# The last pair's turned masks: the odd heads' on TensorE instead of VectorE

### What does this kernel compute?

```python
q = (x @ Wq + bq).reshape(b, n, H, HD)      # k and v likewise; H = 8, HD = 32
scores = jnp.einsum('bqhd,bkhd->bhqk', q, k) / jnp.sqrt(jnp.float32(HD))
scores = scores + (1.0 - adj)[None, None, :, :] * -1000000000.0
attn = jax.nn.softmax(scores, axis=-1)
out = jnp.einsum('bhqk,bkhd->bqhd', attn, v).reshape(b, n, d)
return out @ Wo + bo
x = _layernorm(x + attention(x))
```

### Which lines change?

In the last pair the masks of the heads 1, 3, 5 and 7 of both batches are added by TensorE: the mask is split into a high and a low part (in the tiles of the weight `u3`, no longer wanted), and each half of the turned scores' bank gets identity times high part and identity times low part ahead of the scores' own matmul. `expT` of these heads reads the bank instead of VectorE's sum. The lists of the last pair of all engines are in another order; the other pairs' lists are as they were.

```diff
 TENSOR_FINAL = in_order("""
...
-    score:13+1 wl:20 v:21 score:14+1 w:21 wl:21 score:15+1 tri:00+1 score:16+1 t:20 t:21 mix:03+1
-    mix:07+1 score:17+1 vv:10+1 tr:10+1 x1:00 x1:10 k:00 k:10 st:10+1 st:11+1 q:00 q:10 st:12+1 st:13+1
-    o:00+1 st:14+1 st:15+1 ol:00+1 st:16+1 st:17+1 tri:10+1 score:00 score:01 mix:13+1 score:02 score:10
-    score:11 score:03 score:12 score:13 score:04 score:05 mix:17+1 score:06 score:07 score:14 score:15
-    score:16 tr:00 score:17 vv:00 tr:10 o:10+1 ol:10+1 tri:00 st:00 st:01 st:02 st:03 st:10 tri:10 st:11
-    st:04 st:05 st:12 st:13 st:06 st:14 mix:03 st:15 st:07 st:16 vv:10 st:17 mix:07 mix:13 mix:17 o:00
-    ol:00 o:10 ol:10
+    score:12+1 wl:20 v:21 score:13+1 w:21 wl:21 score:14+1 t:20 score:15+1 t:21 tri:00+1 score:16+1
+    mix:03+1 mix:07+1 score:17+1 vv:10+1 x1:00 tr:10+1 x1:10 k:00 k:10 q:00 st:10+1 st:11+1 st:12+1
+    st:13+1 q:10 st:14+1 o:00+1 st:15+1 ol:00+1 st:16+1 st:17+1 tri:10+1 score:00 score:01 score:02
+    score:03 score:04 mix:13+1 score:05 score:06 score:10 score:11 score:07 score:12 score:13 tr:00
+    mix:17+1 score:14 score:15 score:16 score:17 vv:00 tr:10 o:10+1 ol:10+1 st:00 st:01 tri:00 st:02
+    vv:10 st:03 tri:10 st:10 st:04 st:11 st:05 st:12 st:06 st:13 st:14 st:07 mix:03 st:15 mix:07 st:16
+    st:17 o:00 ol:00 mix:13 mix:17 o:10 ol:10
 """)
 SCALAR_FINAL = in_order("""
...
-    exp2:05 exp:13 exp2:13 exp:14 exp2:14 rows_hi:00 exp:15 exp2:15 exp:06 exp2:06 exp:07 oT_hi:10+1
-    rows_hi:10 exp2:07 exp:16 exp2:16 rows:00 exp:17 exp2:17 expT:00 expT:01 rows:10 expT:02 expT:10
-    expT:11 expT:03 expT:12 expT:04 expT:13 expT:05 expT:14 expT:06 expT:07 expT:15 expT:16 expT:17
-    oT_hi:00 oT_hi:10
+    exp2:11 exp:12 rows_hi:00 exp2:12 exp:13 exp2:13 exp:14 exp2:14 exp:15 exp2:15 exp:06 exp2:06
+    oT_hi:10+1 exp:07 rows_hi:10 exp2:07 exp:16 exp2:16 exp:17 expT:00 rows:00 expT:01 exp2:17 expT:02
+    expT:03 rows:10 expT:10 expT:11 expT:04 expT:05 expT:12 expT:06 expT:13 expT:07 expT:14 expT:15
+    oT_hi:00 expT:16 expT:17 oT_hi:10
 """)
 VECTOR_FINAL = in_order("""
...
-    mask2:13+1 m:20 mask:14+1 rcp:00+1 h_new:20 mask2:14+1 mask:15+1 m:21 h_new:21 mask2:15+1 mask:16+1
-    y1:20 mask2:16+1 mask:17+1 mask2:17+1 norm1:20 vb:10+1 rows_lo:10+1 x1T_lo:00 x1T_lo:10 norm2:10+2
...
-    rows_lo:10 rcp:00 y2:10+1 tmask:00 tmask:01 rcp:10 tmask:02 tmask:03 tmask:10 tmask:11 tmask:04
-    tmask:12 tmask:13 tmask:05 tmask:14 tmask:06 tmask:07 tmask:15 tmask:16 vb:10 tmask:17 oT:00
-    norm2:10+1 oT_lo:00 oT:10 oT_lo:10 y2:00 y2:10 norm2:00 norm2:10
+    mask:12+1 mask2:12+1 m:20 mask:13+1 h_new:20 mask2:13+1 mask:14+1 m:21 h_new:21 rcp:00+1 mask2:14+1
+    mask:15+1 y1:20 mask2:15+1 mask:16+1 mask2:16+1 norm1:20 mask:17+1 vb:10+1 mask2:17+1 x1T_lo:00
...
+    oT:10+1 mask2:17 oT_lo:10+1 rows_lo:10 rcp:00 tmask:00 y2:10+1 rcp:10 tmask:02 vb:00 tmask:10
+    tmask:04 tmask:12 tmask:06 norm2:10+1 vb:10 tmask:14 oT:00 oT_lo:00 tmask:16 y2:00 oT:10 oT_lo:10
+    norm2:00 y2:10 norm2:10
 """)
 DMA_FINAL = in_order("""
...
-    inv:00+1 mx:10+1 store:10+2 k_sh:00 k_sh:01 q_sh:00 k_sh:10 q_sh:10 k_st:00 q_st:00 q_sh:01 k_st:10
-    q_st:10 k_sh:11 q_sh:11 k_st:01 q_st:01 k_st:11 q_st:11 inv:10+1 store:00+1 mx:00 mx:10 inv:00
-    inv:10 store:10+1 store:00 store:10
+    inv:00+1 store:10+2 mx:10+1 k_sh:00 k_sh:01 q_sh:00 q_sh:01 k_sh:10 k_st:00 k_st:01 q_st:00 q_sh:10
+    q_st:01 q_sh:11 k_sh:11 k_st:10 q_st:10 k_st:11 q_st:11 inv:10+1 mx:00 mx:10 store:00+1 inv:00
+    inv:10 store:10+1 store:00 store:10
 """)
...
+MASKED_BY_TENSOR = (1, 3, 5, 7)
...
+        def on_tensor(j, h):
+            return last_pair(j) and h in MASKED_BY_TENSOR
...
                     if h >= 2:
-                        wait_ge(pe, L.flip_masked, at(HEADS, h - 2))
+                        if on_tensor(j, h - 2):
+                            wait_ge(pe, L.probsT_made, at(HEADS, h - 2))
+                        else:
+                            wait_ge(pe, L.flip_masked, flips_masked(j, at, h - 2))
+                    if on_tensor(j, h):
+                        pe.wait_ge(unit_made, 1)
+                        pe.wait_ge(maskT_lo_made, 1)
+                        for n in range(C):
+                            for part in w_s["u3"]:
+                                nc.tensor.matmul(L.flip_bank_of(h)[:, n * N:(n + 1) * N],
+                                                 w_s["adjT"][0][:, 0, 0:P], part[:, n, :],
+                                                 start=(n == 0 and part is w_s["u3"][0]), stop=False,
+                                                 skip_group_check=True)
                     queries, keys = L.query(h), L.key(h)
                     for n in range(C):
                         last = nc.tensor.matmul(L.flip_bank_of(h)[:, n * N:(n + 1) * N],
                                                 keys[:, n * P:(n + 1) * P], queries,
-                                                start=True, stop=True)
+                                                start=not on_tensor(j, h), stop=True, skip_group_check=True)
...
                 if name == "expT":
-                    act.wait_ge(L.flip_masked, head)
+                    if on_tensor(j, h):
+                        act.wait_ge(L.flipped, head)
+                        flipped = L.flip_bank_of(h)[:]
+                    else:
+                        wait_ge(act, L.flip_masked, flips_masked(j, at, h))
+                        flipped = L.neg_flipped[:, h % 2].rearrange("p c n -> p (c n)")
...
+                if name == "maskT_hi":
+                    act.wait_ge(u_prod, nth(j, G, G - 1))
+                    act.wait_ge(mask_made, 1)
+                    copy(flat(w_s["u3"][0]), flat(maskT), maskT_hi_made)
+                if name == "unit":
+                    act.wait_ge(a_prod, nth(j, G, G - 1))
+                    copy(w_s["adjT"][0][:, 0, 0:P], ident[:], unit_made)
...
+                if name == "maskT_lo":
+                    dve.wait_ge(maskT_hi_made, 1)
+                    rest(flat(w_s["u3"][1]), flat(maskT), flat(w_s["u3"][0]), maskT_lo_made)
```

More of the change, by code:

```diff
@@ L88 @@
 TENSOR_FINAL = in_order("""
[L89 to L93, removed]
@@ L94 @@
-    score:07+1 rl:11 z:10 tr:00+1 v:10 vv:00+1 z:11 w:10 x1:10+1 wl:10 st:00+1 st:01+1 v:11 w:11 st:02+1
-    wl:11 k:10+1 st:03+1 st:04+1 o:10+2 ol:10+2 t:10 t:11 st:05+1 q:10+1 u:20 a:20 ul:20 st:06+1 st:07+1
-    a:21 u:21 ul:21 r:20 rl:20 r:21 rl:21 z:20 z:21 score:10+1 score:11+1 v:20 score:12+1 w:20
-    score:13+1 wl:20 v:21 score:14+1 w:21 wl:21 score:15+1 tri:00+1 score:16+1 t:20 t:21 mix:03+1
-    mix:07+1 score:17+1 vv:10+1 tr:10+1 x1:00 x1:10 k:00 k:10 st:10+1 st:11+1 q:00 q:10 st:12+1 st:13+1
@@ L99 @@
-    o:00+1 st:14+1 st:15+1 ol:00+1 st:16+1 st:17+1 tri:10+1 score:00 score:01 mix:13+1 score:02 score:10
-    score:11 score:03 score:12 score:13 score:04 score:05 mix:17+1 score:06 score:07 score:14 score:15
-    score:16 tr:00 score:17 vv:00 tr:10 o:10+1 ol:10+1 tri:00 st:00 st:01 st:02 st:03 st:10 tri:10 st:11
-    st:04 st:05 st:12 st:13 st:06 st:14 mix:03 st:15 st:07 st:16 vv:10 st:17 mix:07 mix:13 mix:17 o:00
-    ol:00 o:10 ol:10
+    w:20+1 wl:20+1 mix:07+2 score:14+2 z:21+1 score:15+2 w:21+1 wl:21+1 score:16+2 u:00 score:17+2 ul:00
@@ new lines @@
+    t:20+1 t:21+1 u:01 ul:01 tr:10+2 vv:10+2 o:00+2 a:00 a:01 x1:00+1 ol:00+2 r:00 st:10+2 st:11+2
+    k:00+1 st:12+2 r:01 st:13+2 rl:00 rl:01 q:00+1 st:14+2 st:15+2 v:00 st:16+2 st:17+2 z:00 w:00
+    tri:10+2 wl:00 z:01 v:01 w:01 wl:01 mix:13+2 mix:17+2 t:00 score:00+1 t:01 score:01+1 u:10
+    score:02+1 u:11 score:03+1 a:10 a:11 score:04+1 ul:10 ul:11 r:10 rl:10 score:05+1 r:11 rl:11
+    score:06+1 score:07+1 z:10 v:10 vv:00+1 tr:00+1 w:10 x1:10+1 v:11 wl:10 k:10+1 z:11 st:00+1 st:01+1
+    w:11 wl:11 st:02+1 q:10+1 o:10+2 st:03+1 t:10 t:11 u:20 ol:10+2 st:04+1 u:21 a:20 st:05+1 a:21
@@ new lines @@
+    st:06+1 ul:20 ul:21 st:07+1 r:20 r:21 rl:20 rl:21 v:20 score:10+1 z:20 score:11+1 z:21 w:20
+    score:12+1 wl:20 v:21 score:13+1 w:21 wl:21 score:14+1 t:20 score:15+1 t:21 tri:00+1 score:16+1
+    mix:03+1 mix:07+1 score:17+1 vv:10+1 x1:00 tr:10+1 x1:10 k:00 k:10 q:00 st:10+1 st:11+1 st:12+1
+    st:13+1 q:10 st:14+1 o:00+1 st:15+1 ol:00+1 st:16+1 st:17+1 tri:10+1 score:00 score:01 score:02
+    score:03 score:04 mix:13+1 score:05 score:06 score:10 score:11 score:07 score:12 score:13 tr:00
@@ L104 @@
+    mix:17+1 score:14 score:15 score:16 score:17 vv:00 tr:10 o:10+1 ol:10+1 st:00 st:01 tri:00 st:02
+    vv:10 st:03 tri:10 st:10 st:04 st:11 st:05 st:12 st:06 st:13 st:14 st:07 mix:03 st:15 mix:07 st:16
+    st:17 o:00 ol:00 mix:13 mix:17 o:10 ol:10
 """)
 SCALAR_FINAL = in_order("""
-    exp2:12+2 exp:13+2 cand:20+1 exp2:13+2 z_tanh:21+1 exp:14+2 exp2:14+2 cand:21+1 exp:15+2 exp2:15+2
-    exp:16+2 exp2:16+2 exp:17+2 oT_hi:00+2 rows_hi:10+2 exp2:17+2 a_hi:00 a_hi:01 x1T_hi:00+1 expT:10+2
-    k_hi:00+1 expT:11+2 r_tanh:00 expT:12+2 expT:13+2 q_hi:00+1 r_tanh:01 z_tanh:00 rh_hi:00 rh_hi:01
```

(84 more changed lines are left out.)

### What does the profiler show before the change?

One profiled execution on the slowest core, in us unless ns is written; L12 is line 12 of the kernel. 1 busy time (PEld: TensorE's weight loads), 2 busy tenths in 40 slices (PEclk: granted clock), 3 DMA queues, 4 the chain that ended last, 5 costly groups with the idle time before them and its releaser, 6 DMA issues.

```text
span 1342.8 us, 27611 instructions
## 1 busy us (share of the span) xinstructions
PE 1287.5 (96%) x8256; PEld 1079.0 (80%) x8256; DVE 1043.8 (78%) x2699; ACT 905.5 (67%) x2219; POOL 412.0 (31%) x391
## 2 busy tenths in 40 slices
PE   6989999999999999999999999999999999999976
PEld 5768878888888888888888888888888888888754
DVE  5457868878787887878778887887878778777877
ACT  4447667676667767667775767767666776777665
POOL 2232432233233322432243233322432243224301
PEclk9999999999999999999999999999999999999968
DMA  5023343453323444243453224444242454323474
GB/s 163 19 47 75 26 87 61 64 95 50 61 49 67 89 63 78 34 83 57 63 95 60 55 46 78 76 63 89 31 76 56 63 94 63 59 44 49 63 120 42
DMA packets 98979, 88.96 MB, mean 66 GB/s; under 512 B 12652, under 2 KB 98924, under 8 KB 98936
## 3 DMA queue, kind: packets, MB, share of 16 engines
q1 hardware_dynamic: 98936, 88.43, 38.5%
HBM read 20.72 MB, written 8.39 MB: 22 GB/s over the span
## 4 chain that ended last, share of the span: by engine, by line
PE 61%; SPq 12%; issue 7%; DMA 5%; POOL 3%; DVE 3%; ACT 3%; POOLq 0%; DVEq 0%; ACTq 0%
PE gate_bank L564 39%; SPq L486 6%; PE score_bank L564 6%; SPq L533 6%; DMA q_stack<-qT_lo 4%; PE score_bank L689 4%; PE mix_bank L736 3%; PE gate_bank L634 2%; PE mix_bank L564 2%; PE flip_bank L721 1%; PE score_bank L721 1%; DVE x L1022 1%; PE score_bank L651 1%; POOL kept L1156 1%; POOL rstd L1161 1%
## 5 line engine op out<-in xcount | busy, mean ns | idle before, releaser
L1145 POOL TENSOR_TENSOR rhT_lo<-rhT,rhT_hi 128x512 fp32r<-128x512 f32 x96 | 123.2, 1298 | 639.9 <-ACT rhT_hi L768 639.8
L853 ACT ACTIVATE stage<-stage,stat 128x256 f32<-128x256 f32 x496 | 246.6, 500 | 52.4 <-DVE stat L1063 52.0
L1063 DVE CUSTOM_DVE_ANT_0 stage<-score_bank,mask 128x256 f32<-128x256 f32 x496 | 189.0, 420 | 68.7 <-PE score_bank L689 60.0
L564 PE MATMUL gate_bank<-aT_hi,w_hi 128*128 128x512 f32 x576 | 230.4, 400 | 2.0 <-DVE w_lo L920 1.7
L564 PE MATMUL gate_bank<-aT_hi,w_lo 128*128 128x512 f32 x576 | 227.7, 395 | 0.0
L564 PE MATMUL gate_bank<-aT_lo,w_hi 128*128 128x512 f32 x576 | 178.2, 395 | 0.0
L867 ACT ACTIVATE probsT<-stage 128x512 f32<-128x512 f32 x248 | 150.3, 624 | 18.8 <-DVE stage L1076 18.7
L564 PEld LDWEIGHTS gate_bank<-aT_hi,w_hi 128*128 128x128 f32 x576 | 108.3, 188 | 23.5 <-issue 2.1
L564 PEld LDWEIGHTS gate_bank<-aT_lo,w_hi 128*128 128x128 f32 x576 | 107.0, 188 | 24.5
L564 PEld LDWEIGHTS gate_bank<-aT_hi,w_lo 128*128 128x128 f32 x576 | 108.5, 188 | 20.5
L689 PEld LDWEIGHTS score_bank<-k_stack,q_stack 96*128 96x128 f32 x496 | 82.3, 192 | 39.0 <-DMA q_stack<-qT_lo 17.1
(11 more groups left out here) (204 smaller groups left out, 3343.0 us busy)
## 6 DMA issues: line engine op xcount, KB each, us to landing
k_stack<-kT_hi SPq DMA_DIRECT2D x124, 128.0 KB, 3.7
q_stack<-qT_hi SPq DMA_DIRECT2D x124, 128.0 KB, 3.3
xT_in<-xT SPq DMA_DIRECT2D x32, 256.0 KB, 3.8
x_in<-x SPq DMA_DIRECT2D x32, 256.0 KB, 4.1
out<-y SPq DMA_DIRECT2D x32, 256.0 KB, 3.5
k_stack<-kT_lo SPq DMA_DIRECT2D x62, 128.0 KB, 4.0
q_stack<-qT_lo SPq DMA_DIRECT2D x62, 128.0 KB, 3.9
stage<-inverse_rows SPq DMA_DIRECT2D x248, 32.0 KB, 4.4
```

Of the source, the lines that this page charges most:

```text
L564: last = nc.tensor.matmul(psum, left_at(left[l], c), right_at(right[r], c), start=(start and n == 0), stop=(stop and n == wanted[-1]), ski ...
L853: nc.scalar.activation(L.neg_scores[:, h % 2, n, :], L.neg_scores[:, h % 2, n, :], ACT.Exp, scale=-1.0, bias=L.stat[b][:, n, 0, h:h + 1], ...
L1063: nc.vector.tensor_tensor_reduce(out=L.neg_scores[:, h % 2, n, :], in0=L.score_bank[h % 2][:, n * N:(n + 1) * N], in1=mask[:, n, :], scale ...
L1145: nc.gpsimd.tensor_tensor(rhT_lo[:, c, :], rhT[:, c, :], rhT_hi[:, c, :].bitcast(f32), ALU.subtract).then_inc(rh_lo_made, 1)
```

### How long did it take before?

| what | value |
|---|---|
| median of three runs | 1342.0 us |
| the profiled execution, its span | 1344.55 us, 1342.8 us |
| PE busy | 1287.5 us (96%) |
| DVE busy | 1043.8 us (78%) |
| ACT busy | 905.5 us (67%) |
| `mask` L1063, one of 496 | 420 ns |
| `tmask` L1076, one of 248 | 685 to 686 ns |
| `expT` L867, one of 248 | 624 ns |

### Did it help?

The kernel needs nearly the same time, 0.22% more.

The change takes 1346.3 us (median of 20 runs, 1344.37 to 1350.31) against 1343.54 us before (20 runs, 1340.61 to 1346.3): a ratio of 1.0022, with a 95% interval of 1.0015 to 1.003. By the medians it is slower by 2.8 us.

The account below looks back on a forecast made before the run. The prediction took transfers issued one after the other on SyncE to bound the last pair's end. Its terms, -0.8 - 0.5 - 2 + 1 = -2.3 us, gave 1339.7 us, between 1334.5 and 1345.0.

Parts of the forecast that it names:

- The end hangs on the transfers, and VectorE's saving is off the path: Last pair's end: serial SyncE transfers set it; the 5.5 us of spared VectorE additions give at most what transfers leave.
- Batch 0's second stacks sooner, so fewer holes among masks and exponentials, 2 us: Last pair's scores: batch 0's second stacks issued six transfers sooner, masks and exponentials with fewer holes, estimated gain 2 us.
- Queries of batch 0 ahead of two turned heads, 0.5 us: Last pair's new order: batch 0's queries stand ahead of two turned heads, a gain of some 0.5 us.
- A store between tops and inverses, plus 1 us: Last pair's transfers: a store of up to 1.50 us moves between tops and inverses, a loss of 1 us.
- `y1` 0.8 us earlier: Last pair's new order: sums into y1 stand two masks earlier, 0.42 us each, gaining about 0.8 us.
- The other side: Turned scores: TensorE's 32 matmuls (3.8 us) push the last mix past the landing, about 3.5 us later, 1345.5; slower: 0.22.

### Why was the prediction wrong?

The prediction said 1339.7 us, 2.3 us less than the 1342.0 us that three runs had given before; the kernel took 1346.3 us, 2.8 us more than the 1343.54 us of 20 runs (ratio 1.0022, 1.0015 to 1.003). So 1.5 us of the miss are the base, and the rest the change.

**The main cause.** Before and after, VectorE's last multiplication waits for eight small transfers that spread batch 1's inverse sums; SyncE issues them behind batch 0's eight. The change's lists make them 2 us later. Counted from the last `y1` sum (the last step of the gated layer, which all lists share), they are issued after 52.4 us in the trace before and 54.5 us in the trace after, and the end moves from 74.2 to 76.3 us. Two things make up nearly all of the 2.03 us: the tops, batch 1's row maxima, are issued 0.80 us later, and from the tops to batch 0's spreading it takes 1.13 us more, since ScalarE copies batch 0's inverse sums only behind its first turned exponential. Eight traces agree on the lists: with those of before 51.5, 52.3 and 52.4 us, with the change's (masks on either engine, with or without the added matmuls, or with the inverses moved ahead) 53.5 to 54.5 us; with the change's beginning and the end of before, 52.7 us. The 5.5 us that VectorE is spared lie beside this path: in 1320 to 1330 us it was busy 6.2 us rather than 9.0 and then idled 1.88 us for the landing.

TensorE's clock has a share too. From the multiplication that waits for the landing to the end it takes 10.69 us before, with batch 0's last sum in between. The change's lists have batch 0's output done by then, and without the 32 matmuls they take 9.37 us there. In the change's own trace batch 1's output product ran at the lower clock level, and it took 10.63 us: the 1.3 us that the new lists gain at the very end were lost again. It ran at the lower level in both traces that have the new lists' end and the matmuls, and at the higher one in both that have that end without them; two of each don't show whether the matmuls bring it about, and how often it happens in the runs that were not traced is not known.

Step by step:

- *The end hangs on the transfers, and VectorE's saving is off the path.* Right. It was then not asked what the lists do to those transfers themselves.
- *Batch 0's second stacks sooner, so fewer holes among masks and exponentials, 2 us.* This is the step that failed. The stacks were issued earlier (the last one ends at 1297.1 rather than 1298.4), and TensorE's wait of 1.01 us for one of them is gone. But from the first mask to the start of the last it takes 16.5 to 17.0 us in three traces with the beginning of before and 17.2 to 17.7 us in five with the change's: in the mean 0.8 us lost where 2 us were to be gained. In place of the one long hole VectorE has waits of 0.34, 0.57, 0.44 and 0.33 us among the masks, for scores and exponentials. That this is because the first scores are now of batch 0 alone, one lane where two took turns, is only argued.
- *Queries of batch 0 ahead of two turned heads, 0.5 us.* Not seen: the first mask starts 25.5 to 26.9 us after the `y1` sum with the beginning of before and 26.1 to 26.6 us with the change's.
- *Masks to tops, which the sum left out.* From the last mask to batch 1's tops it takes 1.97 to 2.00 us in six traces and 2.34 and 2.56 us in two, the change's one of them. In these two, batch 0's value product, which stands ahead of the turning of batch 1's maxima, ran wholly at TensorE's lower clock level (0.21 us a matmul rather than 0.12). Three traces with the same lists up to there have it at the higher level, so these 0.6 us of the tops' 0.80 are not shown to be a price of the lists. The tops of all traces lie at 45.3 to 46.6 us with the change's beginning and 44.1 to 45.6 with that of before; in the mean that is 1.1 us later, and the two ranges overlap.
- *A store between tops and inverses, plus 1 us.* The size was right by luck, 1.13 us, and the cause wrong: the store took 0.39 us and was out of the way before the inverse rows were there. What delayed them had not been read from the lists at all: their turn on TensorE and their copy on ScalarE stand behind batch 0's first turned head and its exponential. From the tops to batch 0's spreading it takes 2.53 us instead of 1.40. With the inverses moved ahead again (and the store ahead of the tops) it takes 1.40, the landing comes 1.03 us and the end 1.02 us sooner in the trace; the kernel takes 1.0012 of before (0.9998 to 1.0025), an interval that holds the change too.
- *`y1` 0.8 us earlier.* From one pair's `y1` sum to the next, the last one, it takes 75.9 us in three traces with the lists of before and 75.7 to 75.8 us in five with the change's: 0.1 to 0.2 us. The two masks moved ahead of it were not what it waited for.
- *The other side: TensorE becomes the bound of the turned heads (the scores with the keys on the partitions), 1345.5 us.* Near the outcome in size, and real, but not what ends last in the change. With TensorE's masks in the lists of before the transfers are as early as before, yet the turned heads take 15.7 us instead of 11.8, nothing waits for the landing any more, and the kernel takes 1.0019 of before (1.0009 to 1.0029). The 32 matmuls are the smaller part: without them the stage still takes 14.35 us. Most of the larger part is the bank: VectorE's addition copied a head out of it and freed it, now it stays taken until ScalarE's exponential has read it, and TensorE waits for ScalarE 1.98 us with the matmuls and 1.95 us without them, and not at all before. The rest may be clock, which differs between these traces. The Trainium skill's page PSUM — Partial Sum Buffer, section PSUM bank collisions raise a hardware error, asks that a bank be guarded by semaphores against use by two engines at once; these waits are such a guard, and the trace shows their price.

So the two halves of the change each lose: the masks on TensorE 0.19% in the old lists, the new lists 0.39% with all masks on VectorE (where the eight additions stand was chosen for that run). Together they lose 0.22%. In the change's own trace TensorE has none of these waits at a bank, and the turned heads are mixed before the landing: the new lists do absorb the longer turned heads, and pay for it at the inverses. Putting back the end of the old lists brings the transfers back and the long turned heads with them, and wins nothing (1.0023, 1.0014 to 1.0032).

What stays open: the intervals of the runs at 1.0011 or 1.0012 overlap that of the change at 1.0022, and the traces of the two runs without the matmuls end within 0.2 us of the trace before (73.98 and 74.17 us after the `y1` sum against 74.15), though their medians are 1.4 us higher (the traced execution of before was itself 1.0 us above its median). Single traces differ by a microsecond and more where the lists are the same. So how the 2.8 us divide between late inverses, the clock of two products and the matmuls is not known to better than about a microsecond. Whether the masks' two-lane interleave would bring the tops back was not tried apart from the rest.

### What carries over to other kernels?

Where the end hangs on a chain of issues, a change is priced by what it does to the first issue of that chain, step by step through every list in front of it; an engine that got 5.5 us lighter beside the chain was worth nothing here. When work moves from the engine that copies out of a bank to the engine that reads it last, the bank is held longer: count the wait of the next writer and not just the added instructions. A new order of a whole stage should be timed apart from the new operation, since each can hide what the other costs.

### What did the runs show of the hardware?

- Most issues of SyncE took about 0.6 us: the eight of a spreading took 5.38 to 5.49 us for batch 0 and 5.87 to 7.38 us for batch 1, and stand in the path one after the other. The Trainium skill's page Trainium Kernel Development and Optimization, section Key Constraints, says that issuing from several engines saves only this issue time; here that time is a part of what the end waits for, beside the landing (4.84 us in the trace before), and no run here moved an issue to another engine.
- The last product of 12 matmuls came after a TensorE idle for more than a microsecond in five traces. After 3.48 us and 2.61 us it ran at the 1.2 GHz level (the change, and the run with the inverses ahead; 0.21 us a matmul), after 3.08, 1.55 and 1.23 us at 2.4 GHz (the new lists without the matmuls, the new lists with all masks on VectorE, and before; 0.12 us a matmul). A longer idle did not decide it. It is worth 1.3 us at the very end: 4.37 us from landing to `y` in the change against 3.11 us without the matmuls.
- Up to the tops of batch 1, three traces whose lists are the same in that stretch (those of before) still differ by 1.5 us (44.07 to 45.55 us after the `y1` sum), so a difference below that can't be read from one pair of traces.
